# Linear-attention stage of a two-layer kernel: the next batch's read-out a body earlier, GpSimd's power ahead of its scatters, and the rows' low halves on VectorE

## The edit

VectorE's read-out of batch b+1 (`reads_in`) moves into body b, and with it TensorE's `reads(b+1)`; for batch 0 both stand ahead of the loop. On VectorE, `x2_apply(b+1)` goes first in the body, `y_stats` of b+2 comes right behind its sum, `low_rows` comes from GpSimd, and `decay_of` stands ahead of the logits. On GpSimd, `low_rows` is gone, all eight scatters of batch b-1 stand in body b, and the power for y (`rstd_of_y`) stands behind three of them. On ScalarE the sixteen scalings are cut into three groups, and `route` and `spread` go last. On TensorE the turn of x2, scores and values go ahead of the logits, and 8 fillers take the place of 16 and 3.

```diff
 # GpSimd
                 rstd_of_y3(b)
                 if prev:
-                    send_of(1 - par, range(FIRST, 2 * FIRST))
-                low_rows(1, b, par)
-                if prev:
-                    send_of(1 - par, range(2 * FIRST, T * K1))
-                pool.wait_ge(slots_ready[1], b + 1)
-                pool.wait_ge(x1_spread, B + b + 1)
-                apart(pool)
-                send_of(par, range(FIRST if nxt else T * K1))
+                    pool.wait_ge(slots_ready[1], b)
+                    pool.wait_ge(x1_spread, B + b)
+                    apart(pool)
+                    send_of(1 - par, range(0, 3))
                 if nxt2:
                     rstd_of_y(B + b + 3)
+                if prev:
+                    send_of(1 - par, range(3, 5))
+                if prev:
+                    send_of(1 - par, range(5, T * K1))
+                if not nxt:
+                    send(1, b, par)
...
 # VectorE
-            def linear_body(b, i, par, prev, nxt, nxt2):
+            def reads_in(b):
                 dve.wait_ge(reads_ready, b + 1)
                 dve.scalar_tensor_tensor(out=y3[:, :, :].rearrange("p t d -> p (t d)"),
...
                 stats(lambda t: y3[:, t, :], stat3, mv3, ve3, var3_ready)
+
+            def linear_body(b, i, par, prev, nxt, nxt2):
+                if nxt:
+                    x2_apply(b + 1)
                 if prev == 2:
                     dve.wait_ge(scattered1[par], 16 * T * K1 * i)
...
                 ins.then_inc(x1_ready, 1)
-                if nxt:
-                    x2_apply(b + 1)
                 if nxt2:
                     pair_up(b + 2, par)
                     add_up(b + 2, par)
+                    y_stats()
+                low_rows(B + b, par)
+                if nxt:
+                    for e in range(T):
+                        decay_of(b + 1, e)
                 take_logits(1, b)
                 choose(1)
                 mark(1)
                 if nxt:
-                    for e in range(T):
-                        decay_of(b + 1, e)
+                    reads_in(b + 1)
                 weigh(1, b)
                 take_ranks(1, b, rank_ps)
                 place(1, b, par)
-                if nxt2:
-                    y_stats()
                 late_weights(b, par)
...
 # ScalarE
+                scale(0)
+                if nxt:
+                    keep_x2_turned(b + 1)
                 act.wait_ge(x1_turned, B + b + 1)
                 nc.scalar.copy(x1_tl[:, :], xbank[:, :]).then_inc(x1_copied, 1)
-                if nxt:
-                    keep_x2_turned(b + 1)
                 high_rows(1, b, i, par)
+                scale(1, 2)
                 high_weights()
-                spread(1, b, par)
-                route(1, b)
-                keep(b)
                 if nxt:
                     keep_values(b + 1)
-                if nxt2 == 2:
-                    scale_results(b + 3, 1 - par, i + 2 if par else i + 1)
+                keep(b)
+                scale(3)
+                route(1, b)
+                spread(1, b, par)
...
 # TensorE
+            def linear_body(b, i, par, nxt, nxt2):
+                if nxt:
+                    turn_x2(b + 1)
                 pe.wait_ge(rank_used[1], b)
                 turn_x1(1, b, xbank)
                 if nxt:
-                    turn_x2(b + 1)
+                    pe.wait_ge(x2_copied, b + 2)
+                    for e in range(T):
+                        write_scores(b + 1, e)
+                    write_values(b + 1)
                 logits(1, b, rt_lg)
                 if nxt:
-                    pe.wait_ge(x2_copied, b + 2)
-                    write_scores(b + 1, 0)
-                if nxt:
-                    for e in range(1, T):
-                        write_scores(b + 1, e)
+                    reads(b + 1)
                 ranks(1, b, rank_ps)
                 if nxt:
-                    write_values(b + 1)
-                    keep_busy(3)
+                    keep_busy(8)
```

More of the change, by code:

```diff
@@ L678, in rstd_of_y3 @@
                 pool.tensor_tensor(rstd3[:, :], ve3[:, :], nhalf, ALU.pow).then_inc(rstd3_ready, 1)
-            FIRST = 3
             def send_of(par, places):
@@ L1221, in _ @@
                 decay_of(0, e)
+            reads_in(0)
             over_attention(dve, linear_body, ch, DVE_STEPS_1)
@@ L1396, in expert_tiles, with scale_rows @@
                 take_out(RING * more + RING - 1, RING - 1, more)
-            def scale_results(b, at, use):
+            def scale_rows(b, at, use, ts):
                 act.wait_ge(gathered[0][at], 16 * use + 16 * at)
-                for t in range(T):
+                for t in ts:
                     for k in range(K0):
@@ L1404, in scale_results @@
                                                    scale=wres[:, bass.ds(b * T + t, 1), k:k + 1].rearrange("p a k -> p (a k)"))
-                ins.then_inc(weighted_in, 1)
+                if T - 1 in ts:
+                    ins.then_inc(weighted_in, 1)
+            def scale_results(b, at, use):
+                scale_rows(b, at, use, range(T))
             def keep_x2_turned(b):
@@ L1419, in high_weights, with scale @@
                     nc.scalar.copy(w1_hi[:, bass.ds((GROUPS_0 + b) * CH, CH)], w_raw[:, par, :]).then_inc(hi_done, 1)
+                def scale(*ts):
+                    if nxt2 == 2:
+                        scale_rows(b + 3, 1 - par, i + 2 if par else i + 1, ts)
+                scale(0)
+                if nxt:
+                    keep_x2_turned(b + 1)
                 act.wait_ge(x1_turned, B + b + 1)
                 nc.scalar.copy(x1_tl[:, :], xbank[:, :]).then_inc(x1_copied, 1)
-                if nxt:
-                    keep_x2_turned(b + 1)
                 high_rows(1, b, i, par)
+                scale(1, 2)
                 high_weights()
-                spread(1, b, par)
-                route(1, b)
-                keep(b)
                 if nxt:
                     keep_values(b + 1)
-                if nxt2 == 2:
-                    scale_results(b + 3, 1 - par, i + 2 if par else i + 1)
+                keep(b)
+                scale(3)
+                route(1, b)
+                spread(1, b, par)
             prep(0)
@@ L1812, in write_values, with reads @@
                 ins.then_inc(vv_ready, 1)
-            def linear_body(b, i, par, nxt, nxt2):
+            def reads(b):
                 pe.wait_ge(vv_copied, b + 1)
@@ L1821, in linear_body @@
                 ins.then_inc(reads_ready, 1)
-                keep_busy(16)
+            def linear_body(b, i, par, nxt, nxt2):
+                if nxt:
+                    turn_x2(b + 1)
                 pe.wait_ge(rank_used[1], b)
@@ L1871, in _ @@
             write_values(0)
+            reads(0)
             over_batches(pe, linear_body)
```

## What the kernel has to compute

```python
# x2 = layernorm(x1 + sum over the 4 chosen experts of w * expert(x1))
v = x2 @ W_write.T
# per batch, in chunks, a decayed sum over earlier tokens:
#   reads[p] = sum_{q<p} gamma^(p-1-q) * (x2[p] . x2[q-1 as key]) * v[q]
attn = x2 + alpha * (reads @ W_read.T)
x3 = layernorm(x2 + attn)
logits = x3 @ Wr                       # 8 experts
top 2 -> softmax -> weights;  out = layernorm(x3 + sum of 2 experts(x3))
```

## Baseline

| | |
|---|---|
| median of 3 runs | 962.27 us (959.61 to 963.18) |
| the profiled execution | 961.31 us, span 959.5 us |
| TensorE busy, share of span | 754.6 us, 79% |
| VectorE | 652.1 us, 68% |
| ScalarE | 518.9 us, 54% |
| GpSimd | 523.7 us, 55% |
| mean granted clock of TensorE | 0.909 |

### One profiled run, no edit

How to read it: one execution, slowest core, us unless ns; L and a number is a source line. 1 busy time by engine, 2 the same in 40 slices (tenths; PEclk the granted TensorE clock), 3 DMA queues, 4 the chain that set the end, 5 groups by cost and what they waited for, 6 DMA issues and landing times.

```text
span 959.5 us, 35381 instructions
## 1 busy us (share of the span) xinstructions
PE 754.6 (79%) x11802; PEld 599.9 (63%) x11816; DVE 652.1 (68%) x1923; ACT 518.9 (54%) x1290; POOL 523.7 (55%) x538
## 2 busy tenths in 40 slices
PE   3889889789988209999999994787887299999900
PEld 0556566566666107999989993454565199999800
DVE  5357687487777606777777874787885377777666
ACT  2455566456565206776677662655532177777623
POOL 2022368476567664777777674156756444444533
PEclk9999999899999659999999997888888599999955
DMA  7011122121222134444444443333211343222153
GB/s 208 23 47 36 42 64 66 40 79 56 67 64 69 59 119 103 106 104 103 112 104 118 110 111 100 131 103 96 86 38 45 91 66 68 60 58 56 47 182 88
DMA packets 136238, 79.73 MB, mean 83 GB/s; under 512 B 104402, under 2 KB 116857, under 8 KB 136144
## 3 DMA queue, kind: packets, MB, share of 16 engines
q1 hardware_dynamic: 122256, 51.76, 22.3%
q0 software_dynamic: 13312, 25.31, 8.3%
q10 hardware_dynamic: 576, 1.34, 0.5%
HBM read 33.12 MB, written 32.63 MB: 69 GB/s over the span
## 4 chain that ended last, share of the span: by engine, by line
PE 58%; DVE 18%; issue 8%; POOL 7%; ACT 3%; DMA 3%; SPq 2%; DVEq 0%; POOLq 0%; ACTq 0%
PE avbank L1746 8%; PE proj L1746 8%; POOL xs L659 5%; PE avbank L1599 4%; PE s L1725 3%; PE s L1727 3%; PE s L1726 3%; PE t L1727 3%; PE t L1725 3%; PE t L1726 3%; PE t L1586 2%; DVE nm L808 2%; DVE rden L828 2%; PE s L1549 2%; DVE yf L1056 2%
## 5 line engine op out<-in xcount | busy, mean ns | idle before, releaser
L718 POOL DMA_INDIRECT yt<-ysb,to_now x224 | 234.7, 1048 | 154.4 <-ACT ysb L1350 82.7
L659 POOL DMA_INDIRECT xs<-x1p,sidx x192 | 190.0, 990 | 135.9 <-ACT prob L1269 54.9
L948 DVE CAST h_hi<-act_out 128x512 bf16<-128x512 f32 x152 | 64.8, 427 | 70.7 <-ACT act_out L1365 62.1
L949 DVE TENSOR_TENSOR h_lo<-act_out,h_hi 128x512 bf16<-128x512 f32 x152 | 105.5, 694 | 5.2
L1269 ACT ACTIVATE prob<-t 128x384 f32<-128x384 f32 (+1 forms) x160 | 73.1, 510 | 42.7 <-PE t L1586 42.6
L1806 PE MATMUL proj<-cb 128*128 128x512 bf16 x164 | 43.7, 414 | 49.6 <-DMA xs<-x1p,sidx 33.9
L1746 PE MATMUL avbank<-w_hi,h_hi 128*128 x448 | 80.8, 220 | 1.6 <-DVE h_lo L949 1.5
L1746 PE MATMUL proj<-w_hi,h_hi 128*128 x448 | 80.8, 220 | 0.6 <-DVE h_lo L964 0.5
L1725 PE MATMUL s<-xt,w_hi 128*128 128x256 bf16 x296 | 80.7, 273 | 0.0
L1727 PE MATMUL t<-xt,w_lo 128*128 128x256 bf16 x296 | 80.7, 273 | 0.0
L1725 PE MATMUL t<-xt,w_hi 128*128 128x256 bf16 x296 | 80.7, 273 | 0.0
(11 more groups left out here) (235 smaller groups left out, 2074.2 us busy)
## 6 DMA issues: line engine op xcount, KB each, us to landing
w_raw<-w_all SPq DMA_DIRECT2D x59, 256.0 KB
gat<-yt SPq DMA_DIRECT2D x7, 1024.0 KB, 5.2
gat<-yt SPq DMA_DIRECT2D x10, 512.0 KB, 4.6
yt<-ysb,to_now POOLq DMA_INDIRECT x224
xs<-tail_rows SPq DMA_DIRECT2D x24, 129.0 KB, 2.4
xs<-x1p,sidx POOLq DMA_INDIRECT x192, 2.8
out<-ow SPq DMA_DIRECT2D x8, 256.0 KB, 2.3
xt<-xs SPq DMA_TRANSPOSE x112
```

What stands on the lines that cost most here:

```text
L659: pool.indirect_dma_start(out=xs[n][:, :], out_offset=bass.IndirectOffsetOnAxis(sidx[:, par, at:at + 1], 0), in_=x1p[:, par, t, k, :], in_ ...
L718: pool.indirect_dma_start(out=yt[n][:, :], out_offset=bass.IndirectOffsetOnAxis(to_now[:, u, s:s + 1], 0), in_=ysb[:, u, s, :], in_offset= ...
L948: ch.link(dve.tensor_copy(h_hi[:, par, c, :], act_out[:, par, c, :]))
L949: dve.tensor_tensor(h_lo[:, par, c, :], act_out[:, par, c, :], h_hi[:, par, c, :], ALU.subtract).then_inc(split_done[n], 1)
```

## Expected

The loop was taken as bound by VectorE's work (15.35 us a body) plus about 2.3 of waits. Seven bodies give -4.1, the end +1.3: -2.8 from 961.31 profiled, 958.5; median 0.96 above, 959.4, range 951.5 to 966.5.

## On the chip

Change in run time: -0.8%.

The changed kernel takes 953.9 us (median of 10) where the kernel before took 963.0 (median of 10): ratio 0.992, 95% interval 0.990 to 0.994, which is 9.1 us. A second set on another occasion gave 0.993 (0.991 to 0.995). The forecast was 959.4 with a range of 951.5 to 966.5: the range held it and the direction was right, but the gain is three times the 2.8 us of the sum, and the result lies outside the likeliest case's own range (956.5 to 962). The time is that of rival 1 (952 to 956).

What follows compares the result with a forecast made beforehand.

Steps and rivals of the forecast that it cites:

- the sum: Whole kernel: seven bodies at 17.1 instead of 17.68 us give -4.1, the end adds 1.3, together -2.8 us.
- the likeliest case: Linear stage: 16.7 to 17.5 us a body, 956.5 to 962 us in all; chance 0.45.
- rival 1: Loop: VectorE is the bound, TensorE keeps pace; 16.0 to 16.6 us a body, 952 to 956; chance 0.20.
- VectorE's work of 16.0 us a body: VectorE in the loop: 15.35 us of present work plus 0.65 for low_rows, the floor of a body.
- The wait for `rstd3` goes, nothing takes its place on GpSimd: x1f on VectorE: comes 3.95 us after the variance, the power costs 1.0; scatters land about 1 us before needed.
- What is late next is TensorE: TensorE in each body: logits ready at 9.6 us, wanted at 8.9, so VectorE waits 0.8; 17.1 a body with read-out.
- another 0.3: Read-out in each body: y3 starts at 12.15 us, where VectorE would come at 11.85, a wait of 0.3.
- Body 6: Last of the seven loop intervals: given no sum of its own, counted at 17.1 us like the rest.
- The end costs 1.3: End of the stage: sixteen scatters back to back, 22.7 us from last x1f to TensorE's release instead of 21.4.
- Rival 2: TensorE: pause grows, scores, values and logits run at half clock; up to 19.5 us a body, 976; chance 0.13.
- Rival 4: SBUF port: VectorE's low_rows waits up to 1.0 us for GpSimd's power; 17.3 to 17.4 a body, 961; chance 0.05.

Runs made afterwards that it cites:

- e8: Changed kernel with three scatters of batch b put back into body b, ahead of GpSimd's power for b+1; 985.6 us, a single time.
- e9: Changed kernel with GpSimd doing five scatters, the power, then the late weights' low halves (last two batches' on VectorE); 0.9883 of the kernel before, 953.8 us.
- e5: Changed kernel without the 8 fillers at the end of each body; 0.9923 of the kernel before, 956.7 us.
- e2: Changed kernel with VectorE's read-out of b+1 last in the body, behind place and late_weights; 0.9921 of the kernel before, 956.5 us.
- e1: Old kernel with GpSimd's new order alone, low_rows still on GpSimd; 0.9946 of the kernel before, 958.8 us.
- e3: Changed kernel with low_rows back on GpSimd, behind its first three scatters; 0.9923 of the kernel before, 956.7 us.
- e4: Changed kernel with the late weights' low halves on GpSimd, a body later, behind its first three scatters; 0.9882 of the kernel before, 953.0 us.
- e6: Changed kernel with 24 fillers in place of 8; 0.9889 of the kernel before, 953.3 us.
- e11: Changed kernel with 24 fillers, decay_of ahead of y_stats and low_rows, five scatters ahead of the power for y; 0.9846 of the kernel before, 950.6 us.
- e7: Changed kernel with late weights' low halves on GpSimd, but the last two batches' on VectorE behind the last place; 0.9891 of the kernel before, 952.7 us.

## Afterwards

### Why the prediction came out as it did

- *VectorE's work of 16.0 us a body*: right. Bodies 2 and 3 are 16.2 and 16.0 with next to no wait.
- *The wait for `rstd3` goes, nothing takes its place on GpSimd*: right. No wait of `x1f` for the power, none of `next_rows` for a DMA; and e8 and e9 show both mechanisms when provoked.
- *What is late next is TensorE*: right in kind, mis-sized. This is the term that failed: "The logits are then ready at 3.3 + 4.1 + 1.2 + 1.0 = 9.6 and VectorE ... waits 0.8", and "another 0.3" for the read-out. Measured, the scores start at 3.2, take 3.69 in the mean (not 4.1), values 0.90 (not 1.2), logits 0.92 (not 1.0): 8.7. Values and logits were taken by busy length, which counts the last product's run-out again; start to start was the right reading. And one mean stood for all bodies: in bodies 2 and 3 the scores took 2.7 and 3.2, and VectorE waited for neither logits nor read-out. In bodies 0 to 5 these waits were 1.3 and 1.0 us in all, where 6 x 1.1 = 6.6 were forecast: 4.3 of the difference.
- *Body 6* was put at 17.1 like the rest, and is 15.5: it has no sum of y and no `y_stats`, and 4.8 us of waits instead (2.4 for the high halves, 0.9 for the scores, 1.4 for the logits, 0.2 for the read-out). It is 1.6 of the difference. The two together are the 6 us between 7 x 17.1 = 119.7 and the loop of 113.7.
- *The end costs 1.3*: it cost 0.5 by TensorE's first filler. The sixteen scatters and their 19.2 us were right; the last landed 2.9 us behind its start and not 3.45.
- *Rival 1* has the time and the bodies (16.0 to 16.7), but not its reason: it wanted the clock at 1.00 and scores of 2.4 us, and the clock was 0.80 to 0.90 and the scores 3.69 in the mean. The range held the result by the share that was kept for it. That the time fell where it did owes something to two terms outside rival 1, body 6 and the end.
- *Rival 2, the slow clock reaches the logits*: it did not in the changed kernel, nor in e5 with a pause of 6 us; in e2 it reached the values in two bodies. *Rival 4, the port*: the low halves on VectorE are not held up by GpSimd (0.69 us each). GpSimd's power beside them took 1.38 to 1.44 us instead of 1.04, in the 2.4 us in which it had nothing else to do.
- *What the change's parts are worth*: e1 shows that GpSimd's order alone has 7.5 of the loop's 10.1 us, 5.0 of it in the wait for the power; e3 that `low_rows` on VectorE has none of it; e2 that VectorE's early read-out has at most 2.9. TensorE's order and ScalarE's were not tried by themselves, so what they have of the gain stays open.

### What to carry to other kernels

Ask first what stands ahead of a small operation on the engine that answers it: a 1 us power behind three scatters kept VectorE waiting 2 us a body in a loop bound by VectorE's work. When two chains are nearly even, work taken off one only turns into its wait for the other (e3), unless it lies in both (e4); read chain lengths from start to start, and give the last, shorter bodies a sum of their own. Fillers are to be judged with the order around them: 24 instead of 8 took 1.4 us out of the loop, and 5.3 together with an earlier `decay_of` and five scatters ahead of the power (e6, e11).

### What the runs showed of the hardware

- TensorE's clock can fall within a busy stretch, and the length of a single pause did not decide it here. With 24 fillers (e6) the read-out of body 2 ran at a granted clock of 0.61 (4.37 us) behind a pause of 1.03 us, with none longer in the two bodies up to it; that of body 4 ran at 1.00 (2.74 us) behind one of 1.02. In e11 pauses of up to 1.75 us, behind the read-out of body 5, left the clock at 1.00. What decides stays open.
- A scatter on GpSimd, 0.96 us as a rule, is held up by a VectorE instruction with two SBUF operands that runs when it begins. It then ended 0.82 to 0.86 us behind the end of that instruction, wherever in it it had begun, and took up to 2.0 us. So it was with 103 of the 104 scatters of the linear stage, over all fourteen traces, that began inside such an instruction and more than 0.16 us ahead of its end. Beside `y3` and `decay_of`, which read one operand from PSUM, none took over 1.04. The longest in e4, VectorE first:

```profile
651.78 1.21 DVE L982 SCALAR_TENSOR_TENSOR gat<-gat 128x1024 f32<-128x1024 f32 x1
651.82 2.00 POOL L659 DMA_INDIRECT xs<-x1p,sidx  x1 [0.30 <-issue]
```

- An add on VectorE with two SBUF operands that had begun 0.58 us before GpSimd's subtraction took 2.31 us instead of 0.69, while the subtraction took its usual 1.17. The Trainium skill, SBUF — State Buffer, section "Who interferes with whom", says that a VectorE instruction with two SBUF inputs contends with a GpSimd instruction that reads SBUF; that the trace bears out. It also says, of VectorE's two-port modes, that whoever issues first gets the shared ports for the whole instruction, and in general that the order of issue decides who is blocked. Pairs here agree: before, the subtraction that came 0.13 us behind an add took 1.58, and in e7, where the subtraction came first by 0.23 us, `low_rows` took 1.50 and ended 0.56 behind it. The long add does not fit by its own start, and in e3 a pair with nearly the same distance (0.57 us) left both at their usual length. But a scatter of GpSimd was under way when it began, and the subtraction followed that scatter within 0.02 us. The same stands behind the add of 2.31 in e7 and a `low_rows` of 1.95 in e4, and each of the three ended 0.56 to 0.57 behind the subtraction, as if it had come second. That the scatter is the reason was not tried. The pairs of e3 and e7, then the scatter of e4:

```profile
671.20 0.69 DVE L974 SCALAR_TENSOR_TENSOR y<-gat,y 128x512 f32<-128x512 f32 x1
671.77 1.15 POOL L666 TENSOR_TENSOR x1p<-x1f,x1p 128x512 bf16<-128x512 f32 x1 [0.62 <-ACT x1p L1282]
...
718.53 1.17 POOL L684 TENSOR_TENSOR w_lo<-w_raw,w_hi 128x512 bf16<-128x512 f32 x1
718.76 1.50 DVE L1100 TENSOR_TENSOR x1p<-x1f,x1p 128x512 bf16<-128x512 f32 x1 [2.40 <-ACT x1p L1293]
...
684.65 1.05 POOL L659 DMA_INDIRECT xs<-x1p,sidx  x1 [0.30 <-issue]
```
